# Attention sums of a graph network: every second quad's second weighted one-hot on ScalarE

## The chip, the cores and the metric

The kernel runs on one core of a Trainium2 chip. The metric is the device time of one launch in microseconds (us), as the median of several runs. A profiled execution of the same program gives the trace. TensorE multiplies matrices, VectorE and ScalarE work element by element, GpSimd does some set-up, and SyncE issues transfers.

## What is computed

Four graph layers with a residual and a layer norm after each: a mean over neighbours, a gated unit, a normalised sum, and a stack of three attention layers. There are 3125 nodes and 103125 edges, sorted by their destination. The change touches the attention layers' last step:

```python
alpha = leaky_relu(alpha_src[src] + alpha_dst[dst] + alpha_e)
ea = exp(alpha - segment_max(alpha, dst)[dst])
coef = ea / segment_sum(ea, dst)[dst]
out = segment_sum(h[src] * coef[:, None], dst)
```

Each of the three layers makes its coefficients and then does this last sum.

## The kernel before

Edges stand in chunks of 128, one edge a partition; there are 816 chunks, and four of them are a quad, so each layer has 204 quads (`QUADS`), in 17 batches of 12 (`BATCH`). A source node's number is split in two: `lo` (its low seven bits) and `hi` (which of 25 blocks of 128 nodes). Destinations being sorted, a quad touches only a small window of them.

`neighbour_sums` (L852) does the sum of a layer. For each quad and each of its four chunks, TensorE multiplies two one-hot matrices: the first, `lo_coef`, is 128 edges by 128 values of `lo` and holds the edge's coefficient in place of a one; the second, `key_hot`, is 128 edges by 200 keys (25 blocks x 8 places). The product, added up in PSUM over the quad's chunks, is a table of 128 x 500: how much of each source node goes to each of 20 destinations. Since fp16 alone would round the coefficient, it is split into two fp16 parts, `coef[:, 0]` and `coef[:, 1]` (the rest), so `lo_coef` has two parts a quad, and a quad takes eight matmuls (L1019). A part's tile has the layout [128 edges, 128 values, 4 chunks], so that one chunk of it is read with a step of four elements.

The engines work side by side:

- SyncE (L889 to L893) loads the plain one-hots `lo_hot`, two quads a transfer, into a ring of four groups; it waits until VectorE has used the old ones (`parts_made`).
- VectorE makes `key_hot` by four comparisons a quad (`key_hot_of`, L924), and both parts of `lo_coef` by one multiplication each (`coef_of`, L915). Both are two quads ahead of the loop, in rings of three (`COEF_RING`, `SUM_KEY_RING`), which it may overwrite once TensorE has built the quad that used the place (`built`). From the third batch on it also adds a finished 80 x 20 window to the result in each quad (`add`, L934).
- TensorE (L1009 to L1027) waits for the quad's keys, its parts and a free bank of four, does the eight matmuls, and after them some of the contraction of the batch before: 25 fp32 matmuls a batch, which the trace shows as 50 instructions (L1002). They stand behind the quads from the third to the twelfth of a batch (`LAG` is 2), four or six instructions each; the first two quads of a batch have none behind them.
- ScalarE (L987) copies each quad's table from PSUM to `table`, scaled. At a batch's first quad it also waits for the contraction of two batches before.

At the end of a pass SyncE waits for every semaphore's last count, clears them, and lets all engines go on. Ahead of `neighbour_sums` stands the block that makes the coefficients; it ends with seven groups of up to 128 chunks, for each of which VectorE takes the coefficient from PSUM into `coef[:, 0]` (L1545) and the rest into `coef[:, 1]` (L1547).

Of the kernel before, what the change touches and what calls it, by code (L numbers as in the profile page):

```python
# [5 lines left out]
P = 128  # L6
# [6 lines left out]
CH = -(-E // (P * BODY)) * BODY  # L13
# [13 lines left out]
QUADS = CH // 4  # L27
# [20 lines left out]
COEF_UNIT = 32768.0  # L48
# [3 lines left out]
LO_GROUPS = 4  # L52
COEF_RING = 3
# [13 lines left out]
ALU = mybir.AluOpType  # L67
ACT = mybir.ActivationFunctionType
# [20 lines left out]
def gnn_kernel(nc, t, out):  # L89
    def sb(name, shape, dt=F32):  # L90
        return nc.alloc_sbuf_tensor(name, shape, dt)
# [3 lines left out]
    def sem(name, kept=False):  # L95
        made = nc.alloc_semaphore(name)
        if not kept:
            phase_own.append(made)
        return made
# [74 lines left out]
    with ExitStack() as stack:  # L174
# [31 lines left out]
        key_made = sem("adj_key_made")  # L206
# [635 lines left out]
    nodes = sb("nodes", [P, NT, D])  # L842
    weights = {k: sb("sb_" + k, list(t[k].shape)) for k in t if k.startswith(GAT_WEIGHTS)}
    coef = sb("coef", [P, 2, CH], F16)
    hi_k = sb("hi_k", [P, CH], BF16)
    passes_i = sb("gat_passes_i", [1, 1], I32)
    iota_key = sb("iota_key", [P, KEYS], BF16)
# [4 lines left out]
    def neighbour_sums(l, acc):  # L852
# [5 lines left out]
        lo_landed = [sem(f"sum{l}_lo_landed{k}") for k in range(LO_GROUPS)]  # L858
        key_made = sem(f"sum{l}_key_made")
        parts_made = sem(f"sum{l}_parts_made")  # L860
        built = sem(f"sum{l}_built")
        copied = sem(f"sum{l}_copied")
        contracted = sem(f"sum{l}_contracted")
# [4 lines left out]
        with ExitStack() as stack, nc.Block() as block:  # L868
# [14 lines left out]
            @block.sync  # L883
            def _(sp):
                sp.dma_start(place[:], d_place).then_inc(landed, 16)
                sp.dma_start(row_f[:], d_row).then_inc(landed, 16)
                passes = sp.value_load(passes_i[0:1, 0:1], min_val=1, max_val=passes_most)
                with sp.Fori(0, passes) as s:
                    for g in range(QUADS // 2):  # L889
                        if g >= LO_GROUPS:  # L890
                            sp.wait_ge(parts_made, 4 * (g - LO_GROUPS + 1))
                        sp.dma_start(lo_hot[:, g % LO_GROUPS].rearrange("p a j k -> p (a j k)"), d_lo[g]
                                     ).then_inc(lo_landed[g % LO_GROUPS], 16)  # L893
                    sp.wait_ge(pass_done, 3)
                    for made, most in ((key_made, CH), (parts_made, 2 * QUADS), (built, QUADS),
                                       (copied, QUADS), (contracted, BATCHES), (added, QUADS), (prepared, 8)):
                        sp.wait_ge(made, most)
                        sp.sem_clear(made)
                    for k in range(LO_GROUPS):
                        sp.wait_ge(lo_landed[k], 16 * len(range(k, QUADS // 2, LO_GROUPS)))  # L900
                        sp.sem_clear(lo_landed[k])
                    sp.sem_clear(pass_done)
                    sp.sem_inc(next_pass, 1)

            @block.vector
            def _(dve):
# [3 lines left out]
                def coef_of(q):  # L910
                    dve.wait_ge(lo_landed[q // 2 % LO_GROUPS], 16 * (q // 2 // LO_GROUPS + 1))
                    if q >= COEF_RING:
                        dve.wait_ge(built, q - COEF_RING + 1)
                    for part in range(2):
                        nc.vector.tensor_tensor(  # L915
                            lo_coef[:, q % COEF_RING, part], lo_hot[:, q // 2 % LO_GROUPS, q % 2],
                            coef[:, part, None, 4 * q:4 * q + 4].to_broadcast([P, P, 4]), ALU.mult
                            ).then_inc(parts_made, 1)
# [59 lines left out]
            @block.scalar  # L978
            def _(act):
                passes = act.value_load(passes_i[0:1, 0:1], min_val=1, max_val=passes_most)  # L980
                with act.Fori(0, passes) as s:
                    for q in range(QUADS):
                        b = q // BATCH
                        if q % BATCH == 0 and b >= 2:
                            act.wait_ge(contracted, b - 1)
                        act.wait_ge(built, q + 1)
                        nc.scalar.activation(table[:, b % 2, :, q % BATCH, :],  # L987
                                             psum[:, q % SUM_BANKS, 0:NT * REG].rearrange("p (h w) -> p h w", w=REG),
                                             ACT.Copy, scale=1.0 / COEF_UNIT).then_inc(copied, 1)
                    act.sem_inc(pass_done, 1)  # L990
                    act.wait_ge(next_pass, s + 1)

            @block.tensor
            def _(pe):
# [13 lines left out]
                with pe.Fori(0, passes) as s:  # L1008
                    for q in range(QUADS):  # L1009
                        b, j = q // BATCH, q % BATCH  # L1010
                        pe.wait_ge(key_made, 4 * q + 4)
                        pe.wait_ge(parts_made, 2 * q + 2)
                        if q >= SUM_BANKS:
                            pe.wait_ge(copied, q - SUM_BANKS + 1)
                        to = psum[:, q % SUM_BANKS, 0:NT * REG].rearrange("p (h w) -> p h w", w=REG)
                        for k in range(4):
                            at = STARTS[k] - STARTS[0]
                            for part in range(2):
                                last = nc.tensor.matmul(  # L1019
                                    to[:, :, at:at + WIN], lhsT=lo_coef[:, q % COEF_RING, part, :, k],  # L1020
                                    rhs=key_hot[:, q % SUM_KEY_RING, k].rearrange("p (h w) -> p h w", w=WIN),
                                    start=k == 0 and part == 0, stop=k == 3 and part == 1, skip_group_check=True)
                        last.then_inc(built, 1)
                        if b >= 1 and j >= LAG:
                            first, end = ((j - LAG + x) * NT // (BATCH - LAG) for x in (0, 1))
                            for h in range(first, end):
                                contract(b - 1, h)  # L1027
                    for h in range(NT):
                        contract(BATCHES - 1, h)
                    pe.sem_inc(pass_done, 1)  # L1030
                    pe.wait_ge(next_pass, s + 1)
# [302 lines left out]
    for l, (din, _) in enumerate(LAYERS):  # L1334
# [128 lines left out]
        with ExitStack() as stack, nc.Block() as block:  # L1463
# [47 lines left out]
            def _(dve):  # L1511
# [31 lines left out]
                for g, n in GROUPS:  # L1543
                    dve.wait_ge(mm, len(GROUPS) + g // P + 1)
                    chain.link(nc.vector.tensor_scalar(coef[:, 0, g:g + n], psum[:, g // P, 0:n], COEF_UNIT, None,  # L1545
                                                       ALU.mult))
                    nc.vector.scalar_tensor_tensor(coef[:, 1, g:g + n], psum[:, g // P, 0:n], COEF_UNIT,  # L1547
                                                   coef[:, 0, g:g + n], ALU.mult, ALU.subtract)

        neighbour_sums(l, acc)  # L1550

# [96 lines left out]
```

## Time and profile before

| what | us |
|---|---|
| median of three runs (2651.9 to 2656.49) | 2654.28 |
| profiled execution | 2655.06 |
| its span, first to last instruction | 2653.4 |
| TensorE busy | 1964.8 |
| VectorE busy | 1945.7 |
| ScalarE busy | 623.1 |

The three attention sums lie at about 1156 to 1502, 1703 to 2049 and 2250 to 2596 us of the span. A busy share is an average over stages with different limits, so the rows below look at these stages alone. Durations of neighbouring instructions on VectorE, ScalarE and TensorE overlap; what one costs in a full stream is the distance from one start to the next.

### The profile page before, as it was taken

What the parts mean: (1) busy time and instruction counts of PE and PEld (TensorE: products, weight loads), DVE (VectorE), ACT (ScalarE), POOL (GpSimd) and SP (SyncE); (2) the same over time, 40 slices, a digit from 0 to 9 for tenths busy, and PEclk for the clock granted to TensorE, in tenths of its full rate; (3) what the DMA queues carried; (4) which work ended last, traced back from release to release, by engine and by line L of the source; (5) the groups of instructions that cost most, each with busy time, mean ns of one, the idle gap of its engine ahead of it and who ended that gap; (6) DMA issues with size and microseconds to landing.
All of it is one profiled execution on the core that took longest, in us unless ns stands there. A gap on an engine that the chain in (4) does not pass through costs nothing. (4 is left out here: it accounts for less than half of the span.)

```text
span 2653.4 us, 51604 instructions
## 1 busy us (share of the span) xinstructions
PE 1964.8 (74%) x18499; PEld 1445.2 (54%) x18525; DVE 1945.7 (73%) x6254; ACT 623.1 (23%) x1077; POOL 108.6 (4%) x126
## 2 busy tenths in 40 slices
PE   3777798678484377339999774299998661899995
PEld 1333444333242376238888664178887650688882
DVE  7999411421515668779999588799996786999986
ACT  6444101111301000013333200033332000333331
POOL 1000000000100021000000030000000400000000
PEclk9999999789698555569999855599999555999996
DMA  2333200000000337222222174122221760222220
GB/s 76 112 112 114 87 0 0 0 1 0 0 1 11 111 120 255 88 71 84 84 85 85 44 255 149 47 88 84 84 86 39 215 215 29 86 85 84 84 61 24
DMA packets 111290, 216.25 MB, mean 81 GB/s; under 512 B 16474, under 2 KB 28936, under 8 KB 110216
## 3 DMA queue, kind: packets, MB, share of 16 engines
q1 hardware_dynamic: 105688, 204.65, 23.9%
q10 hardware_dynamic: 3024, 9.27, 1.0%
q8 instruction: 95, 1.56, 0.2%
q14 instruction: 83, 0.68, 0.1%
q0 software_dynamic: 2400, 0.08, 0.1%
HBM read 181.36 MB, written 32.60 MB: 81 GB/s over the span
## 5 line engine op out<-in xcount | busy, mean ns | idle before, releaser
L1002 PE MATMUL psum<-sum_table,nodes 128*80 128x240 f32 x2550 | 594.8, 366 | 0.0
L1019 PE MATMUL psum<-sum_key_hot,sum_lo_coef 128*128 128x200 bf16 x4896 | 537.7, 259 | 56.8 <-DVE sum_lo_coef L915 42.4
L1019 PEld LDWEIGHTS psum<-sum_key_hot,sum_lo_coef 128*128 128x128 f16 x4896 | 475.7, 114 | 134.6 <-DVE sum_key_hot L924 62.0
L987 ACT ACTIVATE sum_table<-psum 128x500 f32<-128x500 f32 x612 | 359.6, 588 | 736.3 <-PE psum L1019 726.6
L924 DVE TENSOR_SCALAR sum_key_hot<-iota_key,sum_key 128x200 bf16<-128x200 bf16 x2448 | 496.1, 264 | 35.2 <-PE psum L1019 34.6
L915 DVE TENSOR_TENSOR sum_lo_coef<-sum_lo_hot,coef 128x512 f16<-128x512 f16 x1224 | 459.8, 416 | 0.0
L1002 PEld LDWEIGHTS psum<-sum_table,nodes 128*80 128x80 f32 x2550 | 351.7, 150 | 83.5
L1454 PE MATMUL psum<-as_parts,lo_hot 128*128 128x25 bf16 x7344 | 231.5, 183 | 103.7 <-DVE lo_hot L1416 103.5
L1454 PEld LDWEIGHTS psum<-as_parts,lo_hot 128*128 128x128 bf16 x7344 | 211.9, 104 | 123.7 <-issue 123.7
L423 PE MATMUL psum<-adj,parts 128*128 128x512 bf16 (+1 forms) x1199 | 242.6, 357 | 1.9 <-issue 0.7
L397 PE MATMUL psum<-adj_key_hot,adj_lo_hot 128*128 128x200 bf16 x816 | 183.6, 373 | 70.0 <-DVE adj_key_hot L306 70.0
L423 PEld LDWEIGHTS psum<-adj,parts 128*128 128x128 f16 (+1 forms) x1225 | 110.8, 99 | 152.2 <-issue 40.7
L397 PEld LDWEIGHTS psum<-adj_key_hot,adj_lo_hot 128*128 128x128 f16 x816 | 88.8, 134 | 164.4 <-DVE adj_key_hot L306 148.0
L371 ACT CAST adj_counts<-psum 128x500 bf16<-128x500 f32 x204 | 117.4, 575 | 130.8 <-PE psum L397 130.8
L1416 DVE TENSOR_SCALAR lo_hot<-lo_rep,part_id 128x1536 bf16<-128x1536 bf16 x204 | 125.8, 617 | 22.4 <-DMA lo_rep<-e_lo 22.4
L934 DVE TENSOR_TENSOR gat_acc<-gat_acc,psum 80x20 f32 x612 | 101.8, 166 | 42.4 <-PE psum L1002 32.3
L686 DVE TENSOR_TENSOR temp<-psum,temp 128x512 f32<-128x512 f32 (+1 forms) x21 | 13.1, 625 | 163.2 <-PE psum L423 146.2
L1405 POOL DMA_INDIRECT e_first<-node_vals,first_pos x75 | 85.3, 1137 | 1143.0 <-ACTq L1380 1121.0
L306 DVE TENSOR_TENSOR adj_key_hot<-iota_rep,adj_key 128x800 bf16<-128x800 bf16 x204 | 116.0, 569 | 0.0
L1427 DVE TENSOR_REDUCE as_cl<-top 128x300 f32 (+1 forms) x204 | 95.1, 466 | 25.4
L1132 PE MATMUL psum<-ident,col 128*1 128x128 f32 x40 | 11.7, 395 | 122.8 <-DVE col L1150 122.8
L1423 DVE TENSOR_TENSOR top<-psum,hi_hot 128x300 f32<-128x300 f32 x204 | 95.0, 466 | 1.5 <-PE psum L1454 1.3
(279 smaller groups left out, 1402.9 us busy)
## 6 DMA issues: line engine op xcount, KB each, us to landing
lo_rep<-e_lo SPq DMA_DIRECT2D x204, 384.0 KB
sum_lo_hot<-d_lo SPq DMA_DIRECT2D x306, 256.0 KB, 2.6
d_lo<-adj_lo_hot SPq DMA_DIRECT2D x102, 256.0 KB, 2.0
attr<-in_attr ACTq DMA_DIRECT2D x6, 1088.0 KB, 5.0
efirst<-e_first SPq DMA_DIRECT2D x3, 816.0 KB, 5.3
xT<-in_xT ACTq DMA_DIRECT2D x1, 1562.5 KB
temp<-in_x SPq DMA_DIRECT2D x6, 256.0 KB, 4.5
out<-nodes SPq DMA_DIRECT2D x1, 1536.0 KB
```

The costliest lines, as they stand in the source:

```text
L306: nc.vector.tensor_tensor(key_hot[:, q % KEY_RING], iota_rep[:], key[:, None, 4 * q:4 * q + 4].to_broadcast([P, KEYS, 4]), ALU.is_equal).t ...
L371: nc.scalar.copy(counts[:, q % COUNT_RING, :], psum[:, q % COUNT_BANKS, 0:NT * REG]).then_inc(copied, 1)
L397: last = nc.tensor.matmul(to[:, :, at:at + WIN], lhsT=lo_hot[:, q % LO_RING, :, k], rhs=key_hot[:, q % KEY_RING, :, k].rearrange("p (h w) ...
L423: last = nc.tensor.matmul(psum[:, b % 2, 0:n], lhsT=table[:, s, h, :], rhs=adj[:, h, LEFT + lo:LEFT + lo + n], start=j == 0, stop=j == len ...
L915: nc.vector.tensor_tensor(lo_coef[:, q % COEF_RING, part], lo_hot[:, q // 2 % LO_GROUPS, q % 2], coef[:, part, None, 4 * q:4 * q + 4].to_b ...
L924: nc.vector.tensor_scalar(key_hot[:, q % SUM_KEY_RING, k], iota_key[:], key[:, 4 * q + k:4 * q + k + 1], None, ALU.is_equal).then_inc(key_ ...
L934: nc.vector.tensor_tensor(window, window, psum[0:WIDE, OUT_BANK + q // BATCH % 2, q % BATCH * REG:(q % BATCH + 1) * REG], ALU.add).then_in ...
L987: nc.scalar.activation(table[:, b % 2, :, q % BATCH, :], psum[:, q % SUM_BANKS, 0:NT * REG].rearrange("p (h w) -> p h w", w=REG), ACT.Copy ...
L1002: last = nc.tensor.matmul(psum[0:WIDE, OUT_BANK + b % 2, 0:BATCH * REG], lhsT=nodes[:, h, 0:WIDE], rhs=table[:, b % 2, h].rearrange("p j w ...
L1019: last = nc.tensor.matmul(to[:, :, at:at + WIN], lhsT=lo_coef[:, q % COEF_RING, part, :, k], rhs=key_hot[:, q % SUM_KEY_RING, k].rearrange ...
L1416: nc.vector.tensor_scalar(lo_hot[:, k % 2, :], lo_rep[:, k % 4, :], part_id[:], None, ALU.is_equal).then_inc(lo_used, 1)
L1454: last = nc.tensor.matmul(psum[:, k % 2, c * NT:(c + 1) * NT], lhsT=lo_hot[:, k % 2, c * P:(c + 1) * P], rhs=as_parts[:, part, :], start=p ...
```

## The change

A second copy of the rest, `coef_rest`, is kept in fp32, since ScalarE takes its scale per partition from there. It is made by one more VectorE instruction in each of the seven groups. In odd quads VectorE makes the first part alone. The second part of an odd quad is made by ScalarE in `odd_of`: four Copy activations, one for each chunk, each 128 x 128 with a step of four elements in and out. ScalarE makes that of quad 1 ahead of its loop and that of quad q + 2 ahead of its copy of quad q, for odd q. A new semaphore `odd_made` counts them (four a quad). TensorE waits for it in odd quads, SyncE before it overwrites a group, and SyncE clears it with the others.

```diff
+    coef_rest = sb("coef_rest", [P, CH])
+        odd_made = sem(f"sum{l}_odd_made")
@@ SyncE
-                            sp.wait_ge(parts_made, 4 * (g - LO_GROUPS + 1))
+                            sp.wait_ge(parts_made, 3 * (g - LO_GROUPS + 1))
+                            sp.wait_ge(odd_made, 4 * (g - LO_GROUPS + 1))
...
-                    for made, most in ((key_made, CH), (parts_made, 2 * QUADS), (built, QUADS),
+                    for made, most in ((key_made, CH), (parts_made, 3 * QUADS // 2), (odd_made, 2 * QUADS), (built, QUADS),
@@ VectorE, coef_of
-                    for part in range(2):
+                    for part in range(2 - q % 2):
@@ ScalarE
+                def odd_of(q):
+                    act.wait_ge(lo_landed[q // 2 % LO_GROUPS], 16 * (q // 2 // LO_GROUPS + 1))
+                    if q >= COEF_RING:
+                        act.wait_ge(built, q - COEF_RING + 1)
+                    for k in range(4):
+                        nc.scalar.activation(lo_coef[:, q % COEF_RING, 1, :, k],
+                                             lo_hot[:, q // 2 % LO_GROUPS, q % 2, :, k], ACT.Copy,
+                                             scale=coef_rest[:, 4 * q + k:4 * q + k + 1]).then_inc(odd_made, 1)
+
                 with act.Fori(0, passes) as s:
+                    odd_of(1)
                     for q in range(QUADS):
+                        if q % 2 == 1 and q + 2 < QUADS:
+                            odd_of(q + 2)
@@ TensorE
-                        pe.wait_ge(parts_made, 2 * q + 2)
+                        pe.wait_ge(parts_made, 3 * (q // 2) + 2 + q % 2)
+                        if q % 2 == 1:
+                            pe.wait_ge(odd_made, 2 * q + 2)
@@ VectorE, the block ahead of the sums, in each of seven groups
+                    nc.vector.scalar_tensor_tensor(coef_rest[:, g:g + n], psum[:, g // P, 0:n], COEF_UNIT,
+                                                   coef[:, 0, g:g + n], ALU.mult, ALU.subtract)
```

## Rows read from the trace of the kernel before

**Rows 1.** The page: span, busy time of TensorE, and its clock by slice.

```profile
span 2653.4 us, 51604 instructions
PE 1964.8 (74%) x18499; PEld 1445.2 (54%) x18525; DVE 1945.7 (73%) x6254; ACT 623.1 (23%) x1077; POOL 108.6 (4%) x126
...
PEclk9999999789698555569999855599999555999996
```

**Rows 2.** The page, part 5: groups of the sums; busy, mean ns, idle before.

```profile
L1002 PE MATMUL psum<-sum_table,nodes 128*80 128x240 f32 x2550 | 594.8, 366 | 0.0
L1019 PE MATMUL psum<-sum_key_hot,sum_lo_coef 128*128 128x200 bf16 x4896 | 537.7, 259 | 56.8 <-DVE sum_lo_coef L915 42.4
...
L987 ACT ACTIVATE sum_table<-psum 128x500 f32<-128x500 f32 x612 | 359.6, 588 | 736.3 <-PE psum L1019 726.6
L924 DVE TENSOR_SCALAR sum_key_hot<-iota_key,sum_key 128x200 bf16<-128x200 bf16 x2448 | 496.1, 264 | 35.2 <-PE psum L1019 34.6
L915 DVE TENSOR_TENSOR sum_lo_coef<-sum_lo_hot,coef 128x512 f16<-128x512 f16 x1224 | 459.8, 416 | 0.0
```

**Rows 3.** Windows: stretch, length, busy PE, PEld, DVE, ACT, POOL, clock, DMA, GB/s.

```profile
1161.00:1174.00 13.00, 6.93 (x39) 5.45 (x40) 12.76 (x43) 2.35 (x4) 0.00 (x0) 0.50 0.22 77
1174.00:1186.00 12.00, 8.13 (x74) 6.52 (x73) 12.00 (x54) 5.29 (x9) 0.00 (x0) 0.98 0.29 88
...
1850.00:1900.00 50.00, 50.00 (x386) 41.88 (x385) 48.12 (x225) 18.21 (x31) 0.00 (x0) 1.00 0.29 85
```

**Rows 4.** Timeline of TensorE over one batch: start us, length us, what.

```profile
1204.18 2.35 PE L1019 MATMUL psum<-sum_key_hot,sum_lo_coef 128*128 128x200 bf16 x24
1206.37 0.97 PE L1002 MATMUL psum<-sum_table,nodes 128*80 128x240 f32 x4
1207.18 0.89 PE L1019 MATMUL psum<-sum_key_hot,sum_lo_coef 128*128 128x200 bf16 x8
...
1223.05 1.17 PE L1019 MATMUL psum<-sum_key_hot,sum_lo_coef 128*128 128x200 bf16 x11
```

**Rows 5.** Waits from 1204 to 1486 us: in total, times, longest.

```profile
DVE sum_key_hot L924 <- PE psum L1019: 10.9, 29, 0.4
```

**Rows 6.** Timeline of VectorE and then of TensorE in the first quads.

```profile
1175.42 0.81 DVE L924 TENSOR_SCALAR sum_key_hot<-iota_key,sum_key 128x200 bf16<-128x200 bf16 x4
1176.15 0.75 DVE L915 TENSOR_TENSOR sum_lo_coef<-sum_lo_hot,coef 128x512 f16<-128x512 f16 x2
1176.82 0.81 DVE L924 TENSOR_SCALAR sum_key_hot<-iota_key,sum_key 128x200 bf16<-128x200 bf16 x4
...
1177.00 0.89 PE L1019 MATMUL psum<-sum_key_hot,sum_lo_coef 128*128 128x200 bf16 x8 [0.50 <-issue]
```

**Rows 7.** Timeline of VectorE in the block ahead of the first sum.

```profile
1152.15 0.29 DVE L1547 SCALAR_TENSOR_TENSOR coef<-psum,coef 128x128 f16<-128x128 f32 x1
1152.36 0.28 DVE L1545 TENSOR_SCALAR coef<-psum 128x128 f16<-128x128 f32 x1
```

**Rows 8.** ScalarE: timeline of scaled copies; then groups of one line by source.

```profile
713.10 0.37 ACT L499 ACTIVATE temp<-psum,eps_col 128x128 f32<-128x128 f32 x1 [3.30 <-DVE xT L532]
713.36 1.13 ACT L510 ACTIVATE temp<-psum,dinv 128x128 f32<-128x128 f32 x4
...
L518 ACT ACTIVATE parts<-temp 128x128 f16<-128x128 f32 x1 | 0.3, 309 | 0.0
L518 ACT ACTIVATE parts<-psum 128x128 f16<-128x128 f32 x1 | 0.3, 277 | 0.0
```

**Rows 9.** The page, part 5: weight loads from a stepped and a dense tile.

```profile
L1019 PEld LDWEIGHTS psum<-sum_key_hot,sum_lo_coef 128*128 128x128 f16 x4896 | 475.7, 114 | 134.6 <-DVE sum_key_hot L924 62.0
...
L1454 PEld LDWEIGHTS psum<-as_parts,lo_hot 128*128 128x128 bf16 x7344 | 211.9, 104 | 123.7 <-issue 123.7
```

**Rows 10.** Timeline of ScalarE at a batch's start: the copies of quads 24 to 26.

```profile
1205.18 1.98 ACT L987 ACTIVATE sum_table<-psum 128x500 f32<-128x500 f32 x3 [1.42 <-PE psum L1019]
```

**Rows 11.** Timeline of VectorE after the first layer's sum.

```profile
1502.63 1.88 DVE L1558 TENSOR_SCALAR gat_acc<-gat_acc,sb_b_gat 80x3200 f32<-80x3200 f32 x1 [1.19 <-PEq L868]
```

## The prediction

> **What bounds the kernel now.** I read the page first: the span, the busy shares and TensorE's clock by slice [rows 1]. No engine is busy throughout, so an average says little, and the question is what the attention sums alone wait for. The groups of part 5 give their members and counts [rows 2]: 612 quads in three layers (204 each), with 4896 one-hot matmuls (8 a quad), 2550 contraction matmuls (850 a layer, 50 for each of 17 batches of 12 quads), 2448 key comparisons and 1224 weighted one-hots on VectorE (4 and 2 a quad), and 612 ScalarE copies.
>
> The windows view then parts one layer's stage into its beginning and its steady part [rows 3]. The reader should see two regimes. From 1174 to 1186 us VectorE is busy 12.00 of 12.00 us and TensorE only 8.13. From 1850 to 1900 us TensorE is busy 50.00 of 50.00 us and VectorE 48.12: both look full, and only one can be the bound. TensorE's timeline over one batch decides it [rows 4]: 24 one-hot matmuls take from 1204.18 to 1206.37, so 0.73 us a quad; four contraction matmuls take 1206.37 to 1207.18, so 0.2025 us each. Twelve quads and 50 contraction matmuls back to back are 12 x 0.73 + 50 x 0.2025 = 18.89 us, and the next batch begins 18.87 us after this one (1223.05 against 1204.18). There is no hole in it. The waits view of the same stretch agrees [rows 5]: VectorE waits for TensorE, 29 times, 10.9 us, and TensorE waits for nobody. So 16 of 17 batches run at TensorE's pace, with VectorE a few per cent faster.
>
> Only the head of each layer is VectorE's [rows 6]. There are no contractions for the first 12 quads and two more, and TensorE idles 0.50 us before each quad. VectorE's period is 1175.42 to 1176.82, 1.40 us: 0.73 for four comparisons (1175.42 to 1176.15) and 0.67 for two multiplications, 0.335 each.
>
> **The change, part by part.**
>
> *Taken from VectorE:* the second multiplication of every odd quad, 102 a layer, 0.335 us each, 34 us a layer. In the steady part it lies beside TensorE's full work, and VectorE, which already waits, will wait about 2.0 us more in each batch (6 x 0.335). Worth nothing there. What is late next in place of VectorE is what was late already: TensorE's own stream.
>
> In the head it lies on the path. Quads 0 to 14 end by VectorE's pace; the odd ones among them up to 13 are seven: 7 x 0.335 = 2.35 us earlier arrival at the contractions. Quads 2 to 5 run while TensorE is at its lower clock (granted 0.50 from 1161 to 1174, which is 1.2 GHz [rows 3]) so that its quad takes up to 2 x 0.73 = 1.46 us, about as long as VectorE's; these cannot close up at once. VectorE then runs ahead instead, limited by the ring of three (it may begin quad q once q - 3 is built), and when the clock is granted in full (0.98 in the next window) a quad takes TensorE 0.73 and it catches up before quad 7. I therefore keep all seven. Bounds: 0 if the ring or the clock eats the lead, 2.35 if nothing does; I take 2.35, since from quad 7 on TensorE has 0.5 us of idle in each quad to catch up with. Three layers: 7.0 us.
>
> *Added to VectorE:* one more scalar_tensor_tensor for each of seven groups, ahead of the sums, which makes the fp32 remainder. This lies on the path: TensorE's transposes are done early, nothing hides VectorE there, and the block's barrier and the load of the sums follow. The existing twin of it starts 0.21 us before its successor (1152.15 to 1152.36) and takes 0.29 us alone [rows 7]. Since the new one depends on nothing new, I take the overlapped 0.21: six of 0.21 and a short one of about 0.12, 1.4 us a layer. Bounds 1.4 and 6 x 0.29 + 0.21 = 1.95. Below nothing is excluded, as it is work added to an engine that is the last here. Three layers: 4.2 us (to 5.9).
>
> *Added to ScalarE:* for each odd quad four Copy activations of 128x128 with a per-partition scale, fp16 in and out, with a step of four elements. No row has that form. The nearest: four Copies with such a scale from PSUM in fp32, which take 1.13 us together, the first of them starting 0.26 us after an instruction of 0.37 us, so that ScalarE overlaps neighbours by about 0.1 [rows 8]. SBUF as the source costs 309 against 277 ns on another line [rows 8], 0.03 more each. So four cost about 1.26 us. For the step, the nearest row is far away: TensorE's weight loads, which read the same tile with the same step, take 114 ns against 104 ns for a dense tile [rows 9]. Bounds for four: 1.13, and twice the price, 2.5, since nothing here excludes that the step halves the rate; I take 1.26, nearest to the same instruction form. A layer then adds 102 x 1.2 us to an engine that is busy 18.21 of 50 us [rows 3]. Two quads of the steady part take 18.87 / 6 = 3.14 us; ScalarE's two copies (0.49 each with overlap, 588 ns alone [rows 2]) and the four take 2.24. It fits in sum.
>
> The Trainium skill (ScalarE: Activation LUTs, What ACT_TABLE_LOAD costs) gives 186 ns and 0.833 ns an element, about 93 ns for a pointer operand, and 93 ns of overlap; by that four would cost 4 x 293 + 93 = 1.27 us, an estimate from the page, and the forecast would be the same. The same page's Rules for kernel authors speak against the change, since they give multiplications to VectorE as the faster engine per element; the rows here agree (0.335 against 1.26 us for the same tile), but that price is paid on an engine with room.
>
> *Added order on ScalarE:* it must also fit in place. The four activations for quad q + 2 stand ahead of the copy of quad q, behind the copy of q - 1. Their wait (quad q - 1 built) is the one which that copy has passed already, so no new stall is queued there; behind them stand the copies, for which TensorE waits by bank (four) and before a batch's contraction. The tight place is the fourth quad of a batch, because the three before it run without contractions until late: in this stretch quad 24 is copied at 1205.18 [rows 10] and quad 27 starts at 1207.18 [rows 4]. After the copy's 0.49 us the four run 1205.67 to 1206.93. TensorE starts about 0.1 us after its last input in the head (a multiplication that starts at 1176.15 as the first of two ends at 1176.90, and matmuls start at 1177.00 [rows 6]), so they must end by 1207.08. Margin 0.15 us; allowed for four 1.41. Elsewhere three quads take 3 x 0.73 + 14 x 0.2025 = 5.0 us instead of 3.0, and the margin is over 2 us; in the head they take 1.40 + 2 x 1.06 = 3.5, a margin of some 0.6 us. The copies pushed back by 1.26 us meet the contraction of their batch only three quads later. So no cost, by a small margin.
>
> *TensorE* gets one more wait on odd quads. It is dispatched ahead of the stream, which has no hole at any quad now with three conditions each; cost nothing, at most one short issue. *SyncE* waits for one more semaphore and clears it at a pass's end, all engines behind it: from the last add to the next VectorE work there are 1.19 us with eleven such clears [rows 11], so at most 0.1 each; 0.2 us for three layers. Its loads of one-hots wait for ScalarE too, but the ring holds eight quads and is not near.
>
> **Sum.** Against the profiled execution, 2655.06 us (span 2653.4): - 7.0 + 4.2 + 0.2 = - 2.6. That execution is 0.8 us above the median, 2654.28, on which the forecast stands: 2651.7 us, 0.1% faster. The bounds of the terms give 2651.7 to 2653.4, and 2660.4 if no head gain comes and the setup costs most. A measurement here can tell about 0.2%, 5.3 us, from no change, so I forecast a result that reads as no change.
>
> **Rivals.**
>
> 1. *ScalarE is late at the fourth quad of a batch* (slower). It decides when four activations cost over 1.41 us. At 1.7 us TensorE would wait 0.29 us in each of 16 batches with a contraction ahead, three layers: 48 x 0.29 = 14 us, 2665.6. Over 3.14 - 0.98 = 2.16 us ScalarE would be the bound of the whole stage: at 2.5 us, 0.34 x 102 x 3 = 104 us, some 2755. For: no row has the fp16 step, and the margin is a tenth of the cost. Against: every near row gives 1.13 to 1.26. The Trainium skill (SBUF — State Buffer, on cachelines of 16 bytes) lets a stream keep full rate with two accesses a line, and a step of 8 bytes has two; no run here shows it, and it takes nothing from the sum. Chance of a delay beyond measurement 13%, of a smaller one 8%.
> 2. *TensorE's stream itself gets shorter* (faster). Eight matmuls take 0.73 us; if a twentieth of that were a wait on VectorE's writes, unseen as idle, relieving it in odd quads would give 0.04 x 306 = 12 us, 2639. Against: the 0.73 is the same in every quad, whatever VectorE does. 5%.
> 3. *The head gives nothing*: ring and clock keep TensorE's arrival where it was, and only the costs are left: 2658.7, within 0.2%. 7%.
> 4. *The setup cost is hidden*: 2647.3. Speaks against it that VectorE is last there. 4%.
> The forecast itself, 2650 to 2654: 63%.
>
> **How the numbers follow.** Faster by over 0.2% only in rival 2, and a little for luck at the edge: 0.06. Slower by over 0.2%: 13% of rival 1 and 1%: 0.14. The rest is 0.80. The range starts at rival 4 (2647) and takes in rival 3 and the smaller delays of rival 1, to 2662 (a delay of 0.2 us, 48 x 0.2 = 10 us); it leaves out the larger delays and rival 2, a little under 2 in 10.
>
> **What would show it.** In the profile after: 18.87 us from batch to batch as before (right), or TensorE idle ahead of each batch's fourth quad (rival 1). VectorE's wait for TensorE growing by some 2 us a batch. The head's odd quads 1.06 us apart from their successors instead of 1.40. The step from a first to its group's next setup instruction on VectorE 0.21 us longer. The new activations' own row: about 0.38 us long each, 1.26 for four. I am wrong if four cost over 1.41 us, or if the steady batch is not 18.87.

## The result, and the profile after

The changed kernel takes 2661.4 us (median of seven runs, 2659.34 to 2666.67) against 2654.28 before (seven runs too, 2651.9 to 2656.49). The medians differ by 7.1 us; the ratio of the means is 1.0031 with a 95% interval of 1.0020 to 1.0043, so the changed kernel is slower, clear of noise. The forecast was 2651.7 us and no change that can be measured. The time lies in the stated range, but it moved, and the other way.

The profiled execution of the changed kernel took 2660.39 us. Its page, the lines that answer to [rows 1] and [rows 2]; the lines of the code have moved, so that L1036 was L1019 (one-hot matmuls), L1017 was L1002 (contraction), L1002 was L987 (ScalarE's copies), L927 and L918 were L924 and L915 (VectorE), and L989 is new:

```profile
span 2658.7 us, 53469 instructions
PE 1972.0 (74%) x18525; PEld 1439.7 (54%) x18525; DVE 1862.0 (70%) x5969; ACT 987.4 (37%) x2301; POOL 109.5 (4%) x126
...
L1017 PE MATMUL psum<-sum_table,nodes 128*80 128x240 f32 x2550 | 594.9, 366 | 0.0
L927 DVE TENSOR_SCALAR sum_key_hot<-iota_key,sum_key 128x200 bf16<-128x200 bf16 x2448 | 498.4, 267 | 124.0 <-PE psum L1036 123.4
L1036 PE MATMUL psum<-sum_key_hot,sum_lo_coef 128*128 128x200 bf16 x4896 | 535.3, 259 | 58.7 <-DVE sum_lo_coef L918 45.2
...
L989 ACT ACTIVATE sum_lo_coef<-sum_lo_hot,coef_rest 128x128 f16<-128x128 f16 x1224 | 453.3, 566 | 122.1 <-DMA sum_lo_hot<-d_lo 122.1
L1002 ACT ACTIVATE sum_table<-psum 128x500 f32<-128x500 f32 x612 | 380.3, 629 | 257.2 <-PE psum L1036 256.3
...
L918 DVE TENSOR_TENSOR sum_lo_coef<-sum_lo_hot,coef 128x512 f16<-128x512 f16 x918 | 359.1, 419 | 0.0
```

(In such a row stand the busy time in us, the mean length of one in ns, and the idle time before them with what ended it.) VectorE is busy 84 us less and waits for TensorE 123.4 us instead of 34.6 [rows 2]: the work did leave it, and nearly all of it turned into waiting. ScalarE is busy 364 us more. The new row has a mean of 566 ns, where I had priced about 380.

The windows of the head and of the steady part, as in [rows 3]:

```profile
1176.00:1188.00 12.00, 8.82 (x79) 7.08 (x79) 12.00 (x56) 11.62 (x31) 0.00 (x0) 1.00 0.40 111
1850.00:1900.00 50.00, 49.71 (x382) 41.06 (x380) 43.22 (x205) 37.38 (x96) 0.00 (x0) 1.00 0.30 85
```

In the steady part TensorE is no longer busy for all of 50 us. Its timeline over one batch, as in [rows 4]:

```profile
1203.74 2.35 PE L1036 MATMUL psum<-sum_key_hot,sum_lo_coef 128*128 128x200 bf16 x24
1205.93 0.97 PE L1017 MATMUL psum<-sum_table,nodes 128*80 128x240 f32 x4
1206.95 0.89 PE L1036 MATMUL psum<-sum_key_hot,sum_lo_coef 128*128 128x200 bf16 x8
1207.68 1.38 PE L1017 MATMUL psum<-sum_table,nodes 128*80 128x240 f32 x6
...
1222.82 0.89 PE L1036 MATMUL psum<-sum_key_hot,sum_lo_coef 128*128 128x200 bf16 x8
```

Four contraction matmuls last from 1205.93 to 1206.95, 1.02 us instead of 0.81: the batch's fourth quad begins 0.21 us late. The other distances of the batch are as before, and the batch takes 19.08 us (1203.74 to 1222.82) instead of 18.87. ScalarE's timeline of the same stretch shows whom it waits for:

```profile
1204.73 0.59 ACT L1002 ACTIVATE sum_table<-psum 128x500 f32<-128x500 f32 x1 [1.15 <-PE psum L1036]
1205.22 1.47 ACT L989 ACTIVATE sum_lo_coef<-sum_lo_hot,coef_rest 128x128 f16<-128x128 f16 x4
1206.43 1.15 ACT L1002 ACTIVATE sum_table<-psum 128x500 f32<-128x500 f32 x2
```

The four begin 0.49 us after the copy, as forecast, but end at 1206.69, and TensorE's quad starts 0.26 us after that. The waits view of this stage (1204 to 1489 us) names another engine; each line gives the total in us, the times and the longest:

```profile
DVE sum_key_hot L927 <- PE psum L1036: 38.6, 117, 0.4
PEld psum L1036 <- DVE sum_key_hot L927: 6.8, 15, 0.7
PE psum L1036 <- ACT sum_lo_coef L989: 0.3, 1, 0.3
```

TensorE's 15 waits (seen at its weight loads) are put down to VectorE's keys. VectorE was done long before: for the quad at 1206.95 its keys and its first part were ready at 1205.83, 1.1 us ahead. The 15 are the fourth quads of the batches from the third to the seventeenth. Where the engine named had long been done, it was another, here ScalarE.

The head, as in [rows 6]:

```profile
1176.32 0.82 DVE L927 TENSOR_SCALAR sum_key_hot<-iota_key,sum_key 128x200 bf16<-128x200 bf16 x4
1177.05 0.42 DVE L918 TENSOR_TENSOR sum_lo_coef<-sum_lo_hot,coef 128x512 f16<-128x512 f16 x1
1177.38 0.82 DVE L927 TENSOR_SCALAR sum_key_hot<-iota_key,sum_key 128x200 bf16<-128x200 bf16 x4
```

An odd quad takes VectorE 1.06 us (1176.32 to 1177.38). And the setup, as in [rows 7]:

```profile
1152.65 0.29 DVE L1564 SCALAR_TENSOR_TENSOR coef<-psum,coef 128x128 f16<-128x128 f32 x1
1152.86 0.28 DVE L1566 SCALAR_TENSOR_TENSOR coef_rest<-psum,coef 128x128 f32<-128x128 f32 x1
1153.05 0.28 DVE L1562 TENSOR_SCALAR coef<-psum 128x128 f16<-128x128 f32 x1
```

The new instruction costs 0.19 us (1152.86 to 1153.05).

Three stretches, measured between starts in both traces, hold most of the account. Their ends in the first layer, TensorE before and then after:

```profile
1151.31 1.81 PE L1485 MATMUL psum<-ident,by_chunk 128*128 128x128 f32 x7 [18.50 <-DMA by_chunk<-e_coef]
1166.08 3.00 PE L1019 MATMUL psum<-sum_key_hot,sum_lo_coef 128*128 128x200 bf16 x16 [12.96 <-DVE sum_lo_coef L915]
```

```profile
1151.81 1.81 PE L1502 MATMUL psum<-ident,by_chunk 128*128 128x128 f32 x7 [18.54 <-DMA by_chunk<-e_coef]
1167.99 3.00 PE L1036 MATMUL psum<-sum_key_hot,sum_lo_coef 128*128 128x200 bf16 x16 [14.37 <-DVE sum_lo_coef L918]
```

The first two rows of the table are means of the three layers, the batch is a median:

| stretch | before | after | times | us |
|---|---|---|---|---|
| first transpose of the coefficients to first one-hot matmul | 14.79 | 16.08 | 3 | +3.9 |
| first quad to the 25th | 38.11 | 35.75 | 3 | -7.1 |
| a batch in the steady part, the third to the seventeenth of a layer | 18.87 | 19.08 | 45 | +9.5 |
| three of these batches, beyond that | | | 3 | +0.5 |

That makes +6.9 us before rounding. The second batch of a layer is not among the late ones: its fourth quad starts 4.00 us after its first, for the one-hots are still made at VectorE's pace there.

The end of a layer's sum adds to it. The first VectorE work after the sum, as in [rows 11]:

```profile
1505.65 1.88 DVE L1577 TENSOR_SCALAR gat_acc<-gat_acc,sb_b_gat 80x3200 f32<-80x3200 f32 x1 [1.54 <-PEq L870]
```

From the last add to the next VectorE work it is 1.54, 1.24 and 4.40 us in the three layers, where it was 1.19, 1.18 and 3.89: +0.9 us together. From the start of the last contraction matmul to the end of the last add it is 0.5 us less together, which the kernels without ScalarE's help show in part too (4.19, 4.01 and 4.01 us in e1 against 4.36, 4.19 and 4.01 before and 4.00 after). With both, the sums of the three layers take 7.3 us more. The two profiled executions differ by 5.3 us, so what lies outside them was 2 us shorter in the one after; it scatters by a few us from run to run.

### The profile page after: what moved, and what is told of

It is laid out like the page before. It is cut to its first block and busy times, and to the rows that moved or that the text cites. A ratio compares the mean times of both kernels' runs of the same rounds, so it can differ in the third digit from the quotient of the medians.

```text
span 2658.7 us, 53469 instructions
## 1 busy us (share of the span) xinstructions
PE 1972.0 (74%) x18525; PEld 1439.7 (54%) x18525; DVE 1862.0 (70%) x5969; ACT 987.4 (37%) x2301; POOL 109.5 (4%) x126
## 5 line engine op out<-in xcount | busy, mean ns | idle before, releaser
L1017 PE MATMUL psum<-sum_table,nodes 128*80 128x240 f32 x2550 | 594.9, 366 | 0.0
L927 DVE TENSOR_SCALAR sum_key_hot<-iota_key,sum_key 128x200 bf16<-128x200 bf16 x2448 | 498.4, 267 | 124.0 <-PE psum L1036 123.4
L1036 PE MATMUL psum<-sum_key_hot,sum_lo_coef 128*128 128x200 bf16 x4896 | 535.3, 259 | 58.7 <-DVE sum_lo_coef L918 45.2
L1036 PEld LDWEIGHTS psum<-sum_key_hot,sum_lo_coef 128*128 128x128 f16 x4896 | 470.8, 114 | 146.4 <-DVE sum_key_hot L927 82.5
L989 ACT ACTIVATE sum_lo_coef<-sum_lo_hot,coef_rest 128x128 f16<-128x128 f16 x1224 | 453.3, 566 | 122.1 <-DMA sum_lo_hot<-d_lo 122.1
L1002 ACT ACTIVATE sum_table<-psum 128x500 f32<-128x500 f32 x612 | 380.3, 629 | 257.2 <-PE psum L1036 256.3
L1017 PEld LDWEIGHTS psum<-sum_table,nodes 128*80 128x80 f32 x2550 | 351.7, 150 | 83.5
L918 DVE TENSOR_TENSOR sum_lo_coef<-sum_lo_hot,coef 128x512 f16<-128x512 f16 x918 | 359.1, 419 | 0.0
L423 PE MATMUL psum<-adj,parts 128*128 128x512 bf16 (+1 forms) x1225 | 249.1, 359 | 0.0
```

The source lines that it names most:

```text
L423: last = nc.tensor.matmul(psum[:, b % 2, 0:n], lhsT=table[:, s, h, :], rhs=adj[:, h, LEFT + lo:LEFT + lo + n], start=j == 0, stop=j == len ...
L918: nc.vector.tensor_tensor(lo_coef[:, q % COEF_RING, part], lo_hot[:, q // 2 % LO_GROUPS, q % 2], coef[:, part, None, 4 * q:4 * q + 4].to_b ...
L927: nc.vector.tensor_scalar(key_hot[:, q % SUM_KEY_RING, k], iota_key[:], key[:, 4 * q + k:4 * q + k + 1], None, ALU.is_equal).then_inc(key_ ...
L989: nc.scalar.activation(lo_coef[:, q % COEF_RING, 1, :, k], lo_hot[:, q // 2 % LO_GROUPS, q % 2, :, k], ACT.Copy, scale=coef_rest[:, 4 * q ...
L1002: nc.scalar.activation(table[:, b % 2, :, q % BATCH, :], psum[:, q % SUM_BANKS, 0:NT * REG].rearrange("p (h w) -> p h w", w=REG), ACT.Copy ...
L1017: last = nc.tensor.matmul(psum[0:WIDE, OUT_BANK + b % 2, 0:BATCH * REG], lhsT=nodes[:, h, 0:WIDE], rhs=table[:, b % 2, h].rearrange("p j w ...
```

## The experiments

**e1: the setup alone.** The kernel before, with this and nothing else:

```diff
+    coef_rest = sb("coef_rest", [P, CH])
...
+                    nc.vector.scalar_tensor_tensor(coef_rest[:, g:g + n], psum[:, g // P, 0:n], COEF_UNIT,
+                                                   coef[:, 0, g:g + n], ALU.mult, ALU.subtract)
```

> The kernel before, with only the seven extra VectorE instructions of each layer that make the fp32 rest (nobody reads it). The trace of the changed kernel has them 0.19 us apart from their successors and the block 1.30 us longer. My theory (the change is worth -7.0 us in the heads of the layers, +3.9 us in this setup, +10.1 us at the fourth quad of 48 batches): 2658.2 us, +3.9 against before. Rival (the setup is the whole loss, the head and the batches cancel): about +7.

Measured: ratio 1.0012 (1.0002 to 1.0021), 3.2 us by the means. (Here and below a ratio is that of the means against the kernel before, run at the same time, and the us go by it.) In its trace the first stretch takes 16.11 us instead of 14.79, three times 1.3 us, and heads and batches are as before. So by the trace the setup costs the 3.9 us that the theory gave it. It is a real part of the loss and less than half of it, for the mean of the changed kernel was 8.4 us over that of before.

**e2: ScalarE's help one copy earlier.**

```diff
-                        if q % 2 == 1 and q + 2 < QUADS:
-                            odd_of(q + 2)
+                        if q % 2 == 0 and q + 3 < QUADS:
+                            odd_of(q + 3)
```

> The changed kernel, with ScalarE's four activations for quad q + 3 ahead of the copy of quad q for even q, instead of those for quad q + 2 ahead of the copy of odd q. They then begin one copy, about 0.49 us, earlier, which is more than the 0.21 us by which TensorE is late at each batch's fourth quad. My theory: batches of 18.87 us again, 10.1 us saved, 2651.3 us, 3 us under before. Rival (TensorE is late because its sequencer has one more wait, or because ScalarE's traffic slows it): batches stay at 19.08 and the time at 2661.

Measured: ratio 0.9989 (0.9979 to 0.9998), 2.9 us under before. TensorE's and ScalarE's timeline at a batch's start:

```profile
1204.96 2.35 PE L1036 MATMUL psum<-sum_key_hot,sum_lo_coef 128*128 128x200 bf16 x24
1207.15 0.97 PE L1017 MATMUL psum<-sum_table,nodes 128*80 128x240 f32 x4
1207.96 0.72 PE L1036 MATMUL psum<-sum_key_hot,sum_lo_coef 128*128 128x200 bf16 x6
...
1223.83 0.81 PE L1036 MATMUL psum<-sum_key_hot,sum_lo_coef 128*128 128x200 bf16 x7
```

```profile
1205.95 1.50 ACT L989 ACTIVATE sum_lo_coef<-sum_lo_hot,coef_rest 128x128 f16<-128x128 f16 x4 [1.10 <-PE psum L1036]
1207.19 1.14 ACT L1002 ACTIVATE sum_table<-psum 128x500 f32<-128x500 f32 x2
```

The same four activations, 1.50 us long, now end at 1207.45, 0.51 us ahead of the matmul at 1207.96. The batch is 18.87 again (1204.96 to 1223.83), with as much traffic on ScalarE and as many waits on TensorE. So neither the traffic nor the added wait costs anything in a batch by itself. What costs is that the four end too late for the fourth quad, and their place in ScalarE's order decides that. This version keeps the heads' gain (35.77 us) and is what the forecast had described.

**e3: TensorE's new wait put last.** In the changed kernel it stands ahead of the wait for a free bank.

```diff
-                        if q % 2 == 1:
-                            pe.wait_ge(odd_made, 2 * q + 2)
                         if q >= SUM_BANKS:
                             pe.wait_ge(copied, q - SUM_BANKS + 1)
+                        if q % 2 == 1:
+                            pe.wait_ge(odd_made, 2 * q + 2)
```

> The changed kernel, with TensorE's wait for the odd quads' second part put last of its four waits. In the changed kernel the matmul starts 0.26 us after ScalarE's last result, with two more wait instructions standing between; before, 0.10 us after VectorE's. My theory: the handover shrinks by up to 0.15 us, the batch goes from 19.08 to about 18.95, some 6 to 7 us less, 2655. Rival (the handover from ScalarE is long in itself): no change, 2661.

Measured: ratio 1.0006 (0.9997 to 1.0015) against before, where the changed kernel had 1.0031. ScalarE and TensorE at the fourth quad:

```profile
1206.32 1.48 ACT L989 ACTIVATE sum_lo_coef<-sum_lo_hot,coef_rest 128x128 f16<-128x128 f16 x4
```

```profile
1207.94 0.64 PE L1036 MATMUL psum<-sum_key_hot,sum_lo_coef 128*128 128x200 bf16 x5
```

The handover is 0.14 us (1207.80 to 1207.94) instead of 0.26, and the batch 18.97 instead of 19.08. The order of waits alone is worth 0.11 us where the one that is met last is followed by another. That is 4.8 us in 45 batches, where 6 to 7 us were expected: the handover did not shrink to 0.10. The remaining 0.10 us a batch comes from the length of the four.

**e4: early, and both rests made where VectorE is idle.** e2, and in addition the setup's rests move into the sums' block, ahead of the wait for the transfer of `sum_place`:

```diff
+                for g in range(0, CH, P):
+                    n = min(P, CH - g)
+                    nc.vector.scalar_tensor_tensor(coef[:, 1, g:g + n], ...)
+                    nc.vector.scalar_tensor_tensor(coef_rest[:, g:g + n], ...).then_inc(rest_made, 1)
                 dve.wait_ge(landed, 32)
...
+                act.wait_ge(rest_made, -(-CH // P))
```

> As e2_early, and both rests, the fp16 and the fp32 one, are made by VectorE in the sums' own block, while it waits 4.7 us for the transfer of sum_place, not in the block ahead. My theory: the fp32 rest's 3.9 us and the fp16 one's as much again leave the path, about 7.8 us less than e2_early: 2643.5 us, 11 us (0.4%) under before. Rival (the idle time there isn't free, since the work delays the load's wait or the keys): as e2_early, 2651.

Measured: ratio 0.9971 (0.9960 to 0.9983), 7.7 us under before, where 11 were expected. The trace has the first stretch at 13.70 us instead of e2's 16.19, 7.5 us in three layers, near the expected step of 7.8; the means of e2 and e4 show 4.8 us of it, and the intervals are too wide to say that the rest is missing.

**e5 to e8: what four activations cost, and why.** Each is the changed kernel with one thing about them altered. e5 reads and writes 128 neighbours, e6 writes them, e7 reads them, e8 has a constant scale.

```diff
-                        nc.scalar.activation(lo_coef[:, q % COEF_RING, 1, :, k],
-                                             lo_hot[:, q // 2 % LO_GROUPS, q % 2, :, k], ACT.Copy,
+                        nc.scalar.activation(lo_coef[:, q % COEF_RING, 1].rearrange("p j k -> p (j k)")[:, k * P:(k + 1) * P],
+                                             lo_hot[:, q // 2 % LO_GROUPS, q % 2].rearrange("p j k -> p (j k)")[:, k * P:(k + 1) * P], ACT.Copy,
```

> The changed kernel, with ScalarE's activations reading and writing 128 neighbouring fp16 elements each instead of every fourth (the same 512 elements in other groups of four; they are then scaled by another chunk's coefficient, so the sums differ). In the changed kernel four of them take 1.48 us (a pace of 0.306 and 0.56 for the last), and I had priced 1.26 (0.28, 0.38). Theory A (the step of four costs it): a pace near 0.28 and a last one near 0.40, four at about 1.25, the fourth quad hardly late, batches 18.87 to 18.95. Theory B (it is the price of reading and writing SBUF with a scale taken from memory): 0.306 and 0.56 as before, batches 19.08.

> The changed kernel, with the step of four only in what ScalarE reads; it writes 128 neighbouring elements (the sums then differ). Theory A1 (the stepped write costs): four at about 1.25 us, as e5_dense_both. Theory A2 (the stepped read costs) and B: 1.48 us.

> The changed kernel, with the step of four only in what ScalarE writes; it reads 128 neighbouring elements (the sums then differ). Theory A2 (the stepped read costs): four at about 1.25 us. Theory A1 (the stepped write costs) and B: 1.48 us.

> The changed kernel, with the constant 0.5 for the scale that was taken per partition from memory (the coefficient's second part is left out of the odd quads, so the sums differ). If the scale from memory costs what it does elsewhere in the trace before (366 ns for a scaled 128x128 Copy from PSUM against 265 for a plain one), one activation is some 0.1 us shorter, four take 1.1 to 1.4 us, and the fourth quad is late by at most 0.1 us: batches 18.87 to 18.97. If it costs nothing here, 1.48 us and 19.08.

One set of four in each timeline, e5 to e8, behind the copy at a batch's start:

```profile
1205.27 1.27 ACT L989 ACTIVATE sum_lo_coef<-sum_lo_hot,coef_rest 128x128 f16<-128x128 f16 x4
```

```profile
1206.21 1.32 ACT L989 ACTIVATE sum_lo_coef<-sum_lo_hot,coef_rest 128x128 f16<-128x128 f16 x4
```

```profile
1207.09 1.45 ACT L989 ACTIVATE sum_lo_coef<-sum_lo_hot,coef_rest 128x128 f16<-128x128 f16 x4
```

```profile
1207.46 1.35 ACT L989 ACTIVATE sum_lo_coef<-sum_lo_hot 128x128 f16<-128x128 f16 x4
```

Medians over each whole trace: the three distances from one start to the next, the length of the fourth, the time from the start of the first to the end of the fourth, and the batch:

| kernel | start to start | fourth | four | batch |
|---|---|---|---|---|
| changed: step in both | 0.314, 0.305, 0.303 | 0.559 | 1.48 | 19.08 |
| e7: step in what it writes | 0.313, 0.293, 0.292 | 0.548 | 1.45 | 19.04 |
| e8: step in both, constant scale | 0.223, 0.291, 0.291 | 0.551 | 1.36 | 18.95 |
| e6: step in what it reads | 0.304, 0.303, 0.300 | 0.398 | 1.31 | 18.90 |
| e5: no step | 0.292, 0.293, 0.292 | 0.389 | 1.27 | 18.87 |

Theory A1 holds for most of it. Writing every fourth fp16 element makes an activation 0.16 us longer (0.548 against 0.389), but leaves the distance between two almost as it was: the results land later, while the engine takes the next one at nearly the same rate. Reading with the step costs 0.01 us each in rate. Without any step, four cost 1.27 us. The constant scale of e8 makes four 0.12 us shorter, 0.09 of it in the distance from the first to the second and 0.01 in each later one; with a batch of 18.95 this lies just inside what e8's expectation gives for a scale that costs. So the scale from memory is a part of the 1.48 us, but it was in the priced row too. From these four runs only rows of the trace are read, since a single time scatters by more: e7 took 2668 us, while its stretches add up to less than the changed kernel's, and its first sum already began 5.4 us later.

The last column is the second finding. The batch grows by what four exceed 1.27 us: 0.04, 0.09, 0.18 and 0.21 against 0.03, 0.08, 0.17 and 0.21 measured. The room was 1.26 and not 1.41, as 3.00 - 1.00 - 0.49 - 0.25 shows: from quad 24's start to quad 27's before the change, less the time to the start of quad 24's copy, the copy itself, and a handover of 0.25.

**e9: ScalarE's help one copy later.**

```diff
-                        if q % 2 == 1 and q + 2 < QUADS:
-                            odd_of(q + 2)
...
                                              ACT.Copy, scale=1.0 / COEF_UNIT).then_inc(copied, 1)
+                        if q % 2 == 1 and q + 2 < QUADS:
+                            odd_of(q + 2)
```

> The changed kernel, with ScalarE's four activations for quad q + 2 behind the copy of odd quad q instead of ahead of it. My theory (it is the order on ScalarE that makes TensorE wait): they begin 0.49 us after a copy that starts some 0.93 us after the quad, take 1.48 and need 0.25 of handover, so quad q + 2 can't start less than 3.15 us after quad q. It has 2.27 us at the fourth quad of a batch (late by 0.88), 2.67 at the second (late by 0.48), and 3.48 elsewhere: batches of 20.2 us, and in the heads pairs of 3.15 instead of 2.46, some 4.8 us a layer. In all about 70 us over the changed kernel, 2731 us. Rival (the loss comes from more traffic or waits, wherever they stand): near 2661.

Measured: 2728.39 us in a single run, beside 2657.05 before (median of 15). TensorE's timeline over the start of a batch:

```profile
1209.11 0.89 PE L1036 MATMUL psum<-sum_key_hot,sum_lo_coef 128*128 128x200 bf16 x8
1210.30 1.62 PE L1036 MATMUL psum<-sum_key_hot,sum_lo_coef 128*128 128x200 bf16 x16 [0.30 <-DVE sum_key_hot L927]
1211.76 0.97 PE L1017 MATMUL psum<-sum_table,nodes 128*80 128x240 f32 x4
1213.45 0.72 PE L1036 MATMUL psum<-sum_key_hot,sum_lo_coef 128*128 128x200 bf16 x6 [0.72 <-DVE sum_key_hot L927]
...
1229.33 0.89 PE L1036 MATMUL psum<-sum_key_hot,sum_lo_coef 128*128 128x200 bf16 x8
```

The second quad starts 1.19 us after the first instead of 0.73, late by 0.46 (0.48 expected), the fourth 1.69 us after its contraction's start instead of 0.81, late by 0.88 (0.88 expected), and the batch takes 20.22 us (20.2 expected). The heads take 40.3 us, 4.5 more than in the changed kernel (4.8 expected). The run is 71 us over before, some 64 more than the changed kernel where 70 were expected, for the same work one copy later.

**e10: the fp16 rest alone moved, nothing on ScalarE.** The kernel before, with L1547 in the idle place of e4.

> The kernel before, with the fp16 rest alone made by VectorE in the sums' own block, while it waits for the transfer of sum_place; nothing goes to ScalarE. This parts what e4_early_hidden gained. My theory: the block ahead is 1.3 us shorter in each layer, 3.9 us under before (0.15%). Rival (it pushes other work and gives nothing): no change.

Measured: ratio 0.9984 (0.9975 to 0.9993), 4.3 us under before (the medians differ by 2.8). VectorE's timeline ahead of the first sum:

```profile
1158.04 1.40 DVE L909 SCALAR_TENSOR_TENSOR coef<-psum,coef 128x128 f16<-128x128 f32 x7 [1.14 <-PEq L105]
1161.78 0.58 DVE L954 TENSOR_SCALAR sum_valid<-sum_place 128x816 bf16<-128x816 f32 x1 [2.34 <-DMA sum_row_f<-d_row]
```

Seven instructions stand in the wait for the transfer, and 2.34 us of it are still idle. The first stretch is 13.57 us instead of 14.79, 3.7 us in three layers. So a good part of what e4 gains over before has nothing to do with the change to the sums: 4.3 of 7.7 us by the means, 3.7 of 10.3 by the first stretch and the head in the traces.

**e11: ScalarE's help in the heads only.** e4, with the second part on ScalarE for odd quads below 14:

```diff
-                    for part in range(2 - q % 2):
+                    for part in range(2 - (q % 2 if q < HEAD else 0)):
...
-                        if q % 2 == 0 and q + 3 < QUADS:
+                        if q % 2 == 0 and q + 3 < HEAD:
                             odd_of(q + 3)
```

> As e4_early_hidden, but ScalarE makes the second part only for the seven odd quads below 14 of each layer; VectorE makes the other 95 as before the change. My theory (ScalarE's help is worth something only while VectorE is the bound): the same time as e4_early_hidden, 2649 us, 0.3% under before, batches of 18.87 us, heads of 35.8. Rival (relief of VectorE in the steady part is worth something too): slower than e4_early_hidden by up to 3 us or more.

Measured: ratio 0.9962 (0.9948 to 0.9976), 10 us under before, the lowest of all kernels here. Its windows, head and steady part (the third number from the end is the granted clock):

```profile
1174.00:1186.00 12.00, 8.68 (x80) 6.76 (x77) 12.00 (x55) 11.33 (x29) 0.00 (x0) 1.00 0.39 100
1850.00:1900.00 50.00, 50.00 (x392) 42.18 (x390) 47.74 (x222) 18.84 (x33) 0.00 (x0) 1.00 0.30 86
```

The steady part is that of the kernel before, with TensorE busy 50.00 of 50.00 us, and the heads are 35.77 us, as with ScalarE's help throughout. So 95 of the 102 sets of four activations a layer were worth nothing, as the forecast had said of them. That e11 is also faster than e4 is not shown, since their intervals overlap.

## Why the prediction failed, point by point

*The bound.* Right. TensorE's stream without holes bounds the steady part (18.87 us a batch in the kernels before, e1, e2, e4, e5, e10 and e11), and taking work from VectorE there gives nothing (e2 and e4 have the batch of e11, which takes none).

*The head.* Right in its time: 7.0 us forecast, 7.1 read from the traces. The lead was not eaten by the ring or the clock. The stretch at the lower clock did not go as told, though. The same window before and after, which begins 6 us behind the first quad before and 4 us behind it after:

```profile
1172.00:1174.00 2.00, 2.00 (x13) 1.66 (x12) 2.00 (x9) 0.85 (x2) 0.00 (x0) 0.50 0.36 131
1172.00:1174.00 2.00, 1.55 (x15) 1.14 (x13) 2.00 (x10) 1.31 (x4) 0.00 (x0) 1.00 0.23 29
```

In the profiled execution of the changed kernel the full clock (1.00, which is 2.4 GHz) was granted 4 us behind the first quad, and the quads had little to catch up with; before, it was granted 0.50 until 1174, 8 us behind the first quad. e3's trace shows the forecast's case: granted 0.53 from 1173 to 1175, 4 us behind its first quad, its fourth quad starts 5.03 us after the first instead of 4.66, and its tenth 12.05 instead of 12.03. Its head is 35.77 us, so a later rise of the clock took nothing from the gain.

*The setup.* 4.2 us forecast; 3.9 by the traces and 3.2 by e1's means.

*The price of four activations: this is the step that failed.* I took 1.26 us from a scaled Copy out of PSUM plus 0.03 each for SBUF, "nearest to the same instruction form", and set aside the step of four elements on the word of TensorE's weight loads. Without a step the price was right to 0.01 (e5). With the step in what is written it is 1.45 (e7), and in both 1.48. The nearest row was of another engine and of reading, and it bounded nothing about ScalarE's writing. The estimate of 1.27 us from the figures of the Trainium skill (ScalarE: Activation LUTs, What ACT_TABLE_LOAD costs) fits the form without a step, 1.27 in e5. The Trainium skill (SBUF — State Buffer, Specifications (TRN2)) asks for two hits on a cacheline of 16 bytes for full bandwidth. The step of 8 bytes has two, and the rate did stay near that without a step, 0.303 against 0.292 us. What TensorE waits for is the end of the last one, and that comes 0.16 us later with the stepped write.

*The handover: mis-sized as well.* I took 0.1 us from VectorE's results in the head. Here it is 0.25 to 0.26, because the new wait is followed by another on TensorE's sequencer; last in the order it is 0.14 (e3). I had costed the new wait at nothing, since it is dispatched ahead of the stream. That holds as long as it is not the last to be met. The margin of over 2 us that I gave every other odd quad is too much for the second quad of a batch: the three quads before it have ten contraction matmuls and take 4.2 us, which leaves some 1.3. Nothing was lost there in the changed kernel; e9, one copy later, loses 0.46 us at it.

Both went against a margin that I had put at 0.15 us and called small: 0.22 + 0.15 against 0.15 leaves TensorE 0.21 to 0.22 us late. It was late 45 times and not 48, for the second batch of a layer is not tight: 9.5 us, and 0.5 more in three batches. The mechanism and its place were those of the first rival, which said that 0.2 us would cost 10 us, and to which I gave 8% for such a delay and 13% for a larger one. That 10.0 us agrees with it so well is in part luck, since its count was too high by three and the 0.5 us in three batches was in no sum. The odds were wrong rather than the sum: with a margin of a tenth of a term whose form no row had, even chances were due.

*The end of a pass: mis-sized.* I had 0.2 us for SyncE's new wait and clear in three layers; from the last add to the next VectorE work the trace has 0.9 us more. e11 has the same wait and clear and pays 0.06 us a layer, 0.2 in all, so these two cost what was forecast. The rest, 0.3 us in the first layer and 0.45 in the third, stands in the changed kernel and in e2, e3 and e5 to e9 alike, and in e4 in the first layer alone. What makes it is not shown.

*What the change does otherwise.* Of ScalarE's table, its own order behind the copies, and SyncE's loads nothing in the trace after shows a cost. In three of its batches the fourth quad is later by another 0.1 to 0.3 us. One of them, the twelfth batch of the first layer, is the latest in e3 and e5 to e8 as well, and is on time within 0.03 us in e2 and e4, where there is a margin; what delays it was not tested.

## What to carry to other kernels

Work handed to an idle engine must fit in its place in that engine's order as well as in its sum: find the shortest distance between the result it waits for and the one that waits for it (here three quads without contraction, 3.0 us), and add up the chain with the handover in it. Start such work at the earliest point its buffers allow (e2), put the wait that is met last at the end of the list (e3), and give help only where the helped engine is the bound (e11). An idle wait for a transfer is a good place for small setup work (e4, e10).

## What I had not expected of the hardware

A ScalarE Copy of 128x128 fp16 that writes every fourth element takes 0.55 to 0.56 us from start to end, and 0.39 to 0.40 when it writes neighbours, while the distance between two in a row is 0.29 to 0.31 us in both. So the stepped write was cheap in rate and dear in latency here, and only whoever waits for the last one pays. Reading with the same step costs 0.01 us. The scale from memory costs little here once such instructions follow each other: with a constant scale the first of four is followed after 0.223 instead of 0.314 us, but the later ones after 0.291 instead of 0.303 to 0.305. (Elsewhere in the trace before a scaled Copy of 128x128 from PSUM takes 366 ns and a plain one 265.)
